# Twelve of the 24 gathering transfers of q and k issued on GpSimd's queue

## The diff under test

The six transfers of q's half `e` = 1 and the six of k's half `e` = 1 are issued by GpSimd, with a semaphore of their own; the twelve with `e` = 0 stay on SyncE. Both queues wait for all twelve of q before they issue k's, and TensorE waits for both semaphores. k's second half now waits for its third piece as a whole, where before each piece was waited for by itself.

```diff
-        stacks_in = count("stacks_in", 4 * len(PIECE_OF[0]) + 1, 16)
+        stacks_in = count("stacks_in", 2 * len(PIECE_OF[0]) + 1, 16)
+        stacks_in_pool = count("stacks_in_pool", 2 * len(PIECE_OF[0]), 16)
...
+        def stack_piece(queue, landed, m, n, e):
+
+            stack = (q_st, k_st)[m]
+            for i in range(ROWS):
+                if PIECE_OF[m][i] == n:
+                    rows = slice(ROWS * e + i, KROWS, 2 * ROWS)
+                    landed.step(queue.dma_start(stack[rows], pieces[m][:, n, e, :]))
...
-            for e in range(2):
-                wait(piece3, e + 1)
-                for n in range(PIECES):
-                    stack_piece(0, n, e)
-            wait(stacks_in, 2 * ROWS)
+            wait(piece3, 1)
+            for n in range(PIECES):
+                stack_piece(sp, stacks_in, 0, n, 0)
+            wait(stacks_in, ROWS)
+            wait(stacks_in_pool, ROWS)
...
             wait(piece3, 3)
             for n in range(PIECES):
-                stack_piece(1, n, 0)
-            for n in range(PIECES):
-                wait((piece1, piece2, piece3)[n], 4)
-                stack_piece(1, n, 1)
+                stack_piece(sp, stacks_in, 1, n, 0)
...
+            pool.wait_ge(ev("ones_out"), 16)
+            pool.wait_ge(piece3.sem, piece3.at(2))
+            for n in range(PIECES):
+                stack_piece(pool, stacks_in_pool, 0, n, 1)
+            pool.wait_ge(stacks_in.sem, stacks_in.at(ROWS))
+            pool.wait_ge(stacks_in_pool.sem, stacks_in_pool.at(ROWS))
+            pool.wait_ge(piece3.sem, piece3.at(4))
+            for n in range(PIECES):
+                stack_piece(pool, stacks_in_pool, 1, n, 1)
             pool.wait_ge(ev("gates_ready"), 1)
...
-            wait(stacks_in, 4 * len(PIECE_OF[0]) + 1)
+            wait(stacks_in, 2 * len(PIECE_OF[0]) + 1)
+            wait(stacks_in_pool, 2 * len(PIECE_OF[0]))
```

More of the change, by code:

```diff
@@ L465, in own_step @@
             eng.wait_ge(o.sem, o.at(o.made))
+        ROWS = len(PIECE_OF[0])
+        def stack_piece(queue, landed, m, n, e):
[4 more added lines that the diff above has]
+                    landed.step(queue.dma_start(stack[rows], pieces[m][:, n, e, :]))
         block = ctx.enter_context(nc.Block())
@@ L499, in _ @@
             sp.wait_ge(ev("ones_out"), 16)
-            ROWS = len(PIECE_OF[0])
             def wait(c, n):
                 sp.wait_ge(c.sem, c.at(n))
[L505 to L511, removed]
-            for e in range(2):
-                wait(piece3, e + 1)
-                for n in range(PIECES):
-                    stack_piece(0, n, e)
-            wait(stacks_in, 2 * ROWS)
+            wait(piece3, 1)
[3 more added lines that the diff above has]
+            wait(stacks_in_pool, ROWS)
             stacks_in.step(sp.dma_start(k_st[KROWS:NEAR].rearrange("n h t -> n (h t)"),
```

## The program it belongs to

```python
q_c = jnp.einsum('bthl,ld->bhtd', q_lat, Wq_up_c)
q_e = jnp.einsum('bthl,ld->bhtd', q_lat, Wq_up_e)
k_c = jnp.einsum('bthl,ld->bhtd', k_lat, Wk_up_c)
k_e = jnp.einsum('bthl,ld->bhtd', k_lat, Wk_up_e)
cos, sin = _rope_cache(t, DHE)
q = jnp.concatenate([q_c, _apply_rope(q_e, cos, sin)], axis=-1)
k = jnp.concatenate([k_c, _apply_rope(k_e, cos, sin)], axis=-1)
scores = jnp.einsum('bhqd,bhkd->bhqk', q, k) * scale
scores = jnp.where(causal[None, None], scores, -jnp.inf)
att = jax.nn.softmax(scores, axis=-1)
```

## Baseline

| | |
|---|---|
| time, median of 3 runs | 700.07 us (691.38 to 701.41) |
| time of the profiled execution | 691.98 us |
| its span, slowest core | 690.2 us |
| TensorE busy | 524.4 us (76%) |
| VectorE busy | 481.1 us (70%) |
| ScalarE busy | 274.1 us (40%) |
| GpSimd busy | 270.5 us (39%) |
| SyncE's and ScalarE's DMA queues | 14.5% and 0.5% of 16 engines' span |

### One profiled run, no edit

The page is one execution under the profiler, slowest core; times in us unless marked ns, Lnnn a source line. Parts: engine busy times, 40 slices in busy tenths (PEclk is TensorE's granted clock), DMA queues, the critical chain, the costliest instruction groups (busy, mean ns, idle before and its releaser), DMA issues.

```text
span 690.2 us, 9275 instructions; the slowest of 8 cores (684.3 to 690.2 us)
## 1 busy us (share of the span) xinstructions
PE 524.4 (76%) x3666; PEld 343.7 (50%) x3666; DVE 481.1 (70%) x820; ACT 274.1 (40%) x341; POOL 270.5 (39%) x186
## 2 busy tenths in 40 slices
PE   3999068999989899997979456646745565698998
PEld 3846045555545576664433143434534343575476
DVE  4157249588888525568686999999999999965001
ACT  1222001334343468645676443333343334154410
POOL 1000031399998001001112787677777667001100
PEclk9999569699999999999995756765588777599999
DMA  8914684000000000000000101001100100000001
GB/s 224 304 50 152 177 250 135 3 2 3 1 4 2 3 2 2 3 0 1 2 1 32 60 31 62 31 30 47 46 31 31 61 30 1 0 1 0 1 15 47
DMA packets 19682, 32.45 MB, mean 47 GB/s; under 512 B 4051, under 2 KB 12755, under 8 KB 19635
## 3 DMA queue, kind: packets, MB, share of 16 engines
q1 hardware_dynamic: 18406, 30.73, 14.5%
q10 hardware_dynamic: 1232, 1.12, 0.5%
HBM read 24.25 MB, written 1.21 MB: 37 GB/s over the span
## 4 chain that ended last, share of the span: by engine, by line
PE 42%; DVE 29%; issue 14%; DMA 5%; ACT 5%; SPq 3%; POOL 0%; DVEq 0%; POOLq 0%; ACTq 0%
DVE arena L1312 10%; DVE arena L1324 9%; PE PS L1553 5%; PE PS L1510 5%; DVE slots L1149 4%; PE PS L1797 4%; PE PS L1807 4%; PE PS L1523 3%; DMA arena<-arena 3%; SPq L511 2%; PE PS L1383 2%; PE PS L1782 2%; DMA arena<-in_WqT 2%; PE PS L1424 2%; PE PS L1657 2%
## 5 line engine op out<-in xcount | busy, mean ns | idle before, releaser
L1757 PE MATMUL PS<-ident,arena 128*128 128x128 f32 x512 | 101.8, 364 | 95.3 <-DVE arena L1324 68.7
L719 POOL TENSOR_TENSOR arena<-arena 128x1024 f32<-128x1024 f32 x64 | 151.6, 2371 | 56.3 <-DVE arena L1324 52.8
L1757 PEld LDWEIGHTS PS<-ident,arena 128*128 128x128 f32 x512 | 82.4, 189 | 127.6 <-DVE arena L1324 59.7
L1324 DVE TENSOR_TENSOR_SCAN arena<-PS,arena 128x1024 f32<-128x1024 f32 x64 | 145.1, 2272 | 0.0
L1149 DVE TENSOR_REDUCE slots<-PS 128x1 f32<-128x512 f32 (+1 forms) x192 | 98.6, 553 | 43.0 <-PE PS L1513 30.3
L918 ACT ACTIVATE PS<-arena,a_neg 128x1024 f32<-128x1024 f32 x64 | 71.5, 1117 | 87.6 <-DVE arena L1324 87.0
L893 ACT ACTIVATE arena<-PS 128x1024 f32<-128x1024 f32 x72 | 73.6, 1024 | 76.6 <-PE PS L1523 56.0
L1312 DVE SCALAR_TENSOR_TENSOR arena<-PS,c_t,arena 128x512 f32<-128x512 f32 x112 | 77.8, 728 | 2.1 <-PE PS L1757 1.7
L1510 PE MATMUL PS<-arena 96*128 96x512 bf16 (+1 forms) x192 | 62.7, 350 | 6.2 <-DVE slots L1149 2.7
L1523 PE MATMUL PS<-arena 99*128 99x128 bf16 x576 | 58.0, 224 | 2.2 <-DMA arena<-n_pieces 1.9
L1553 PE MATMUL PS<-arena 128*32 128x128 f32 x1152 | 53.7, 284 | 0.0
(11 more groups left out here) (237 smaller groups left out, 857.4 us busy)
## 6 DMA issues: line engine op xcount, KB each, us to landing
arena<-b_d SPq DMA_DIRECT2D x16, 512.0 KB, 3.6
arena<-arena SPq DMA_DIRECT2D x24, 256.0 KB
z_first<-in_x SPq DMA_DIRECT2D x2, 512.0 KB, 8.0
arena<-in_WqT SPq DMA_DIRECT2D x1, 1024.0 KB, 12.2
arena<-in_WkT SPq DMA_DIRECT2D x1, 1024.0 KB, 15.1
w_in<-in_WvT SPq DMA_DIRECT2D x1, 1024.0 KB, 17.7
X<-in_L_ffn_W_expT SPq DMA_DIRECT2D x1, 1024.0 KB, 13.7
w_con<-in_L_ffn_W_con SPq DMA_DIRECT2D x1, 1024.0 KB, 9.9
```

What stands on the lines that cost most here:

```text
L719: u_ready.step(pool.tensor_tensor(u_r[n % URING], dtx[:, d], bb[(s + 1) % 2], ALU.mult))
L1324: h_ready.step(V.tensor_tensor_scan(h_r[n % HRING], a_psum[n % 2], u_r[n % URING], 0.0, ALU.mult, ALU.add))
L1757: last = tr(PS[:, TURN_BANKS[n % len(TURN_BANKS)], d * P:(d + 1) * P], h_r[(s * DTL + d) % HRING][:, i * P:(i + 1) * P], ident[:, :])
```

## A guess before measuring

TensorE's wait for the gathers, through SyncE's issues and two landings, was taken as the bound; k landing 9 us sooner gives 683 us from the profiled 692 us, 691 us from the median 700 us; 687 us taken, range 678 to 698 us.

## Measured

Change in run time: +0.8%.

The kernel after takes 700.23 us in the median of 12 runs (694.26 to 729.07), the kernel before 700.15 us (691.38 to 718.97); the ratio of the comparable runs is 1.008 (95% interval 1.0043 to 1.0117). Timed a second time, both kernels side by side, the ratio is 1.002 (0.9991 to 1.005): 693.54 us after, 692.59 us before. The ratios compare only executions in which neither die was slowed down; the medians hold all executions.

What follows compares the result with a forecast made beforehand.

Steps and rivals of the forecast that it cites:

- half busy DMA engines: Gathers before the attention: while only gathers run, DMA engines are half busy at 160 to 190 GB/s; issue alone doesn't set the end.
- 3 MB of k at 190 to 220 GB/s in 14 to 16 us: k's gathers: about 3 MB from 65.5 us at some 190 to 220 GB/s, until about 81 us.
- Six issues on each queue end near 72 us instead of 78 us: k's gathers: six issues on each of two queues, side by side, end near 72 us instead of 78 us.
- The q half gains almost nothing: q's gathers: second six still start when their pieces are made, near 55 us; six issues and a landing end near 65 us.
- The loads take a part, say 2 us: k's gathers: weight loads behind SyncE's six start earlier and take say 2 us, so k lands near 83 us.
- The attention behind shifts as a whole: After k's landing: the attention, a chain of TensorE and VectorE, moves as a whole with its start.
- The way to the slower side: GpSimd issues of 2.5 us: q lands near 72 us, k past 95 us, about 703 us; slower by over 2%: 0.11.
- the 9 us that should have been saved: Last k transfer before the attention: landing near 83 us instead of 92.1 us saves 9 us.

## Looking back

### Why the prediction was wrong

The main cause. The second queue took issues off SyncE, but the gathers were limited by how fast their bytes move, and a second queue hardly raised that rate. With SyncE alone, q's gathers moved at 196 GB/s (54 to 60 us); GpSimd's six, alone on the engines, moved at 188 GB/s; ScalarE's, where it issued them in GpSimd's place, at 197 GB/s. With the weight loads held back until all gathers had landed, k's gathers took 23.9 us from one queue and 23.0 us from two. The change therefore gave k 0.9 us and cost q 2.1 us, the attention began 39.2 us after q's pieces instead of 38.1 us, and the kernel took the same time: a ratio of 1.002 (0.9991 to 1.005) when timed again. The rate hangs on the rows written: with 64 rows a transfer instead of eight, GpSimd's queue moved 238 GB/s.

The step that failed: half busy DMA engines were read as room for a higher rate. The trace of the kernel before has a share of 0.52 to 0.53 while only gathers run, and the prediction let 3 MB of k go at 190 to 220 GB/s in 14 to 16 us, then added 2 us for the loads. From two queues and with no load beside them those 14 to 16 us measured 23.0 us. The engines' time did fill up, to a share of 1.03 at 201 GB/s from 75 to 80 us, where the kernel before had 0.53 at 161 GB/s: twice the engines' time for a quarter more bytes. Even with no load beside them, k's gathers ran at 161 GB/s from one queue and 181 GB/s from two, in the middle of their run. The 161 GB/s were in the rows of the kernel before and should have been the bound; at that rate k's 3.1 MB need 19.5 us, and a slow start and end come on top (63 GB/s from 64 to 69 us and 71 GB/s from 86 to 88 us on one core, with one queue and the loads held). The chain of waits before had a second sign: k's last transfer landed 14.7 us after its issue, so the queue wasn't short of issues.

The Trainium skill, "DMA: Bandwidth & Descriptors", section "Issuing engines are not separate DMA queues", says that issuing from several engines at once saves only the time of issuing; k's 0.9 us agree, and q's loss of 2.1 us is more than it says. The Trainium skill, same page, section "Why a DMA increments its semaphore by 16 and not by 1", says that a transfer runs on the largest number of engines up to 16 that divides the slowest dimension of both sides, here 128 and 8, so eight. The share of 52% for SyncE's and ScalarE's queues agrees; the 95% of GpSimd's queue doesn't (the section names an exception for that queue), and the measurement decides.

"Six issues on each queue end near 72 us instead of 78 us": half right. GpSimd issued k's six in 3.6 us, but SyncE's six took 9.4 us on the profiled core, where twelve had taken 12.5 us. The first two took 0.6 us each and the third 3.7 us. That an issue takes longer while the transfers ahead of it are slow to move, so that its length was partly an effect of the rate, fits this; no run shows it.

"The q half gains almost nothing": the sign of what it does was missed. With q on both queues it landed 13.6 us after its pieces instead of 11.6 us. With only k split, q was back at 11.55 us and the attention began 1.45 us earlier than before. With ScalarE issuing in GpSimd's place the loss was 0.5 us, so most of the 2 us belongs to GpSimd's queue with these rows; with other rows written (by both queues) it was gone (11.4 us). Which of its parts makes it (the tail of the last packets, or two kinds of queue meeting on one engine) stays open.

"The loads take a part, say 2 us": right in size and wrong in place. Held back until all gathers had landed, they gave k 2.6 us, with the split and without it: a cost of the kernel before that the change left as it was.

"The attention behind shifts as a whole": right for this change. 536 us pass from its start to the last feed-forward block's first product in both kernels. The later start of about 1 us is found again at the end; the median core was 2.0 us longer, and where the second microsecond arose was not found.

The way to the slower side, issues of 2.5 us on GpSimd that make q land late, didn't happen: an issue there took 0.60 us. q did land late, by 2 us, but not for want of issues.

The second timing's 693.5 us lies inside the stated range of 678 to 698 us, but that is luck: the kernel before took 692.6 us there, and the 9 us that should have been saved were not.

### What to carry to other kernels

A DMA share of one half is no reserve by itself: ask how many bytes per microsecond this shape of transfer has reached anywhere in the trace, and price the stretch by that before counting issues. A transfer that lands long after its issue is a sign that more issues won't help: here, moving half of the issues gave k 0.9 us and cost q 2.1 us. When two transfers of one size differ in rate, look at the rows they write. Loads that nobody waits for yet can go behind the gathers (2.6 us of k here), if what they feed can wait.

### What the runs showed of the hardware

GpSimd's transfers of 256 KB used nearly all engines' time (95%) in packets of about 4 KB (0.94 MB in 229 packets over 512 B) where SyncE's used 52% in packets of about 2 KB (1.18 MB in 574 packets over 512 B), at nearly one rate, 188 and 196 GB/s. With other rows written, GpSimd's queue went from 188 GB/s (eight rows) to 238 GB/s (64 rows), and SyncE's from 196 GB/s (eight rows) to 122 GB/s (mostly 32 rows), both with the engines fully busy. k's gathers were slower than q's, 161 against 197 GB/s, with the same shapes and no load beside them, in stretches near 200 and near 100 GB/s; their rows are written in another order, and whether that is the cause was not tried.
